# VectorE's order in one place of a two-layer cross-attention kernel

**Profile.** One profiled execution on the slowest core, in us unless ns is written; L12 is line 12 of the kernel. 1 busy time (PEld: TensorE's weight loads), 2 busy tenths in 40 slices (PEclk: granted clock), 3 DMA queues, 4 the chain that ended last, 5 costly groups with the idle time before them and its releaser, 6 DMA issues.

```text
span 1321.6 us, 29147 instructions
## 1 busy us (share of the span) xinstructions
PE 1220.9 (92%) x9280; PEld 1066.1 (81%) x9280; DVE 861.8 (65%) x1618; ACT 932.0 (71%) x3309; POOL 489.9 (37%) x554
## 2 busy tenths in 40 slices
PE   3599999999999999999999999999999999999997
PEld 2578888878888888888888888888888888889876
DVE  4566766667756667766666766666766676766662
ACT  4277677677677777777677677677776778677675
POOL 3244333344334344343344333344333334333322
PEclk8699999999999999999999999999999999999999
DMA  7222122212122222122222122222122221122100
GB/s 266 76 69 71 44 88 79 79 63 66 60 87 80 79 75 65 50 87 79 79 81 65 42 87 80 79 75 76 39 87 79 83 83 63 42 84 87 57 1 17
DMA packets 56019, 97.41 MB, mean 74 GB/s; under 512 B 12652, under 2 KB 43116, under 8 KB 55928
## 3 DMA queue, kind: packets, MB, share of 16 engines
q0 software_dynamic: 9216, 50.34, 11.8%
q1 hardware_dynamic: 46712, 46.21, 11.6%
HBM read 80.25 MB, written 16.28 MB: 73 GB/s over the span
## 4 chain that ended last, share of the span: by engine, by line
PE 83%; DVE 11%; issue 3%; DMA 1%; ACT 1%; POOL 0%; SPq 0%; POOLq 0%; ACTq 0%
PE turn_ps L855 21%; PE turn_ps L991 13%; PE score_ps L855 12%; PE c_ps L975 11%; PE g_ps L917 9%; PE pT_ps L962 7%; PE g_ps L855 7%; DVE prod L642 3%; PE turn_ps L879 2%; DVE q_lo L598 1%; DVE wn L636 1%; DVE neg_max L695 1%; DVE rden L632 1%; DVE rsum L699 1%; DVE w L618 1%
## 5 line engine op out<-in xcount | busy, mean ns | idle before, releaser
L345 POOL TENSOR_TENSOR probs<-probs,rsum 128x480 f32<-128x480 f32 x256 | 252.7, 987 | 735.8 <-DVE rsum L699 735.4
L475 ACT ACTIVATE probs<-score_ps,neg_max 128x120 f32<-128x120 f32 x1024 | 357.1, 375 | 51.5 <-DVE neg_max L695 51.3
L475 ACT ACTIVATION_READ_ACCUMULATOR probs<-score_ps,neg_max 128x1 f32 x1024 | 227.0, 222 | 0.1
L467 ACT ACTIVATE q_hi<-turn_ps 128x512 fp32r<-128x512 f32 x128 | 76.8, 600 | 181.3 <-PE turn_ps L855 181.0
L695 DVE TENSOR_REDUCE neg_max<-score_ps 128x4 f32<-128x480 f32 x256 | 165.6, 647 | 51.6 <-PE score_ps L855 49.4
L962 PE MATMUL pT_ps<-ident,probs 128*120 128x128 f32 x1024 | 159.4, 278 | 35.2 <-ACT pT_sb L485 24.1
L485 ACT ACTIVATE pT_sb<-pT_ps 120x512 f32<-120x512 f32 x256 | 155.1, 606 | 44.8 <-PE pT_ps L962 43.8
L962 PEld LDWEIGHTS pT_ps<-ident,probs 128*120 128x120 f32 x1024 | 111.4, 137 | 78.2 <-POOL probs L345 56.4
L855 PE MATMUL score_ps<-k_hi,q_hi 128*128 128x240 f32 x512 | 151.1, 295 | 21.6 <-DVE q_lo L598 20.1
L975 PE MATMUL c_ps<-pT_sb,v_sb 120*64 120x256 f32 x1024 | 148.8, 414 | 3.5 <-ACT pT_sb L485 1.5
L991 PE MATMUL turn_ps<-w1o_hi,c_hi 128*128 128x256 f32 x512 | 148.9, 291 | 1.9 <-DVE c_lo L598 1.4
(11 more groups left out here) (103 smaller groups left out, 3033.5 us busy)
## 6 DMA issues: line engine op xcount, KB each, us to landing
xT_in<-in_xT SPq DMA_DIRECT2D x32, 256.0 KB, 2.6
x_in<-in_x SPq DMA_DIRECT2D x32, 256.0 KB, 3.3
out<-y SPq DMA_DIRECT2D x32, 256.0 KB, 2.2
kv_table<-kv SPq DMA_DIRECT2D x32, 240.0 KB, 2.4
ctxT_in<-in_ctxT SPq DMA_DIRECT2D x32, 120.0 KB, 2.5
ctx_in<-in_ctx SPq DMA_DIRECT2D x32, 120.0 KB, 3.5
v_sb<-in_w1v SPq DMA_DIRECT2D x1, 1024.0 KB, 7.8
near<-in_w1q SPq DMA_DIRECT2D x1, 1024.0 KB, 10.0
```

Source lines behind the costliest of these rows:

```text
L345: pool.tensor_tensor(p, p, rsum[:, g % 4, :].unsqueeze(2).broadcast_to([P, HG, CTX]), ALU.mult).then_inc(norm_done, 1)
L467: act.activation(q_hi[k % 2][:, :, :].rearrange("p a n -> p (a n)"), turn_ps[BANK[f"q_{k}"]][:, :], ACT.Copy).then_inc(q_hi_done, 1)
L475: last = act.activation(probs[g % 4][:, h, :], score_ps[g % 2][:, h * CTX:(h + 1) * CTX], ACT.Exp, bias=neg_max[:, g % 4, h:h + 1], accum_ ...
```

**Old kernel.**

- time, median of 3 runs: 1323.93 us (1321.42 to 1324.82)
- the profiled execution's time: 1323.49 us
- its span: 1321.6 us
- TensorE (PE) busy: 1220.9 us, 92%
- ScalarE (ACT) busy: 932.0 us, 71%
- VectorE (DVE) busy: 861.8 us, 65%
- GpSimd (POOL) busy: 489.9 us, 37%
- chain that ended last: PE 83%, DVE 11%, issue 3%
- mean granted TensorE clock: 0.973

**Task.**

```python
# layer 0
w = jnp.square(jax.nn.relu(scores))
w = jnp.where(mask, w, 0.0)                       # |position - index| <= 1
denom = jnp.maximum(w.sum(-1, keepdims=True), EPS_DEN)
out = jnp.einsum('bhqk,bhkd->bhqd', w / denom, v)
x = x_tokens + out @ Wo.T
# layer 1
scores = jnp.einsum('bhqd,bhkd->bhqk', q, k)
attn = jax.nn.softmax(scores.astype(jnp.float32), axis=-1)
ctx = jnp.einsum('bhqk,bhkd->bhqd', attn, v)
return hidden_states + ctx @ wo
```

**Modification.** The two calls `maxima(b, 5)` and `q_low(b, 3)` are taken from behind `recip(b, 4)` and from behind `value_products0(s, u, 0)` and put in front of `recip(b, 3)` and of `weights_inverted(s)`. No instruction is added or removed, and no other engine's order is touched.

```diff
                     weights_summed(s)
                 if back:
+                    maxima(b, 5)
                     recip(b, 3)
                 if front:
                     weights_guarded(s)
+                if back:
+                    q_low(b, 3)
+                if front:
                     weights_inverted(s)
                     weights_normed(s)
                 if back:
                     recip(b, 4)
-                    maxima(b, 5)
                 if front:
                     value_products0(s, u, 0)
-                if back:
-                    q_low(b, 3)
-                if front:
                     pair_sum0(s, 0)
```

**Estimate beforehand.** VectorE's chain of waits, with TensorE waiting there, was taken to bound the changed stretch; 31 batches x 1.2 us = 37 us gave 1361 us, plus 5 us for TensorE's clock gave 1366 us, range 1346 to 1390.

**Outcome.** The edit cost 5.3% of the run time.

The changed kernel takes 1393.88 us (median of 4 runs, 1392.78 to 1394.86) where the kernel before takes 1324.38 us beside it; the ratio is 1.0529, with a 95% interval of 1.0511 to 1.0548. That is 69.5 us more, or 2.2 us for each of the 31 batches that have both a `front` and a `back`.

The account below looks back on a forecast made before the run.

Parts of the forecast that it names:

- the pauses': TensorE's waits in the changed stretch: 1.2 us more a batch, 31 x 1.2 = 37 us, giving 1361 us.
- The main cause: VectorE's queue: low part can't start before 631.4, group 4's reciprocal moves from 630.99 to about 633.0, score product 1.0 to 1.2 us later.
- The gain that was sought: Score product's idle before the last queries' low part: starting that earlier would, taken alone, give back 0.63 us.
- first term: TensorE's clock after the pause: a longer pause should let it fall in more batches; 5 us, up to 25 possible.
- second term: GpSimd's product of group 4: begins 0.24 us after the reciprocal, takes 0.99 us, until 634.2; group 4's transposes follow at about 634.25.

**Why the prediction was wrong.**

The kernel was forecast to get slower, to 1366 us in a range of 1346 to 1390 us. It got slower, to 1393.9 us, just above the range. The wait was forecast in the right place; two terms of the sum were too small, the clock's by 20 us and the pauses' by 9 us.

- **The main cause.** The low part was forecast to hold, on VectorE's ordered queue, the reciprocal of group 4 behind ScalarE's high part, and with it GpSimd's product, group 4's transposes and the next score product. It does: VectorE stood still for 0.91 us in front of the low part, and group 4's reciprocal came 1.58 us later. With group 4's reciprocal put back in front of the low part, and all else of the change kept, the kernel took 1314.6 us, not 1393.9 us. With only the low part moved it took 1389.0 us, with only the maximum moved 1333.0 us, against 1323.0 us before.
- **The gain that was sought.** The score product waited 0.63 us a batch for the low part. That wait went away as forecast; but it ended behind other waits, and those grew by more.
- **The failed step, first term: "TensorE's clock adds to it ... I put 5 us on this".** It measured about 25 us: TensorE was busy 25.6 us longer with the same instructions. At the longer pause or just behind it the granted clock fell to 0.50 in every middle batch (29 of 29), where before it fell in 12 of 29. A fall costs 1.3 us in the kernel before (40.3 against 38.95 us a batch). The forecast had seen one batch with a fall and one without and took the present mix as nearly settled; the batches of the whole trace should have been counted, and the price of a fall in each of the 17 remaining batches, 17 x 1.3 = 22 us, taken as the likely case once the pauses nearly doubled.
- **The failed step, second term: GpSimd's product of group 4 "takes 0.99 us".** It took 1.67 us. The maximum that used to stand between group 4's reciprocal and VectorE's value product of layer 0 was gone, so the value product started 0.13 us ahead of GpSimd's, and GpSimd's paid; in the kernel before, GpSimd's started first and the value product paid, with 1.41 us in place of 0.96 us. With only the low part moved, so that the maximum stood between them again, GpSimd's took 0.98 us. In part this was made good: with no product of GpSimd beside them the weights took 0.26 us, not 0.63 us, so that group 4's reciprocal came 1.6 us later and not 2.0 us later. TensorE's pauses went from 1.66 to 3.14 us a batch, 1.48 us more, or 46 us over 31 batches, where 1.2 us and 37 us were forecast. Yet the right duration would not have given the right sum: with the low part moved alone GpSimd's product took 0.98 us, much as assumed, and the kernel still took 1389.0 us. There TensorE waited 0.64 us for another of VectorE's low parts in two of three batches, and the clock fell in all 29 again.
- **The range.** 46 us and about 25 us are 71 us; measured were 69.5 us. The forecast named 25 us for the clock as possible, but beside the 37 us that still gives only 1386 us; the range had no room for a slower GpSimd product.

The Trainium skill, "SBUF — State Buffer", section "SBUF: two separate sides", has a rule that bears on the second term: a VectorE instruction with two SBUF inputs and a GpSimd instruction that reads SBUF want the same pair of ports, and whichever starts first keeps it for its whole duration. The traces agree in both directions: 1.67 us for GpSimd's where the value product began first, 1.42 us for the value product where GpSimd's began first. They look like turns taken. In the first case the value product ended at 662.80 + 0.96 = 663.76 us and GpSimd's at 662.93 + 1.67 = 664.60 us, 0.84 us behind it; in the latter GpSimd's product ended at 669.05 + 0.98 = 670.03 us and the value product at 669.43 + 1.42 = 670.85 us, 0.82 us behind it.

**What to carry to other kernels.**

Before an instruction that waits is moved up in an ordered queue, look at when its input is written and what short instructions stand behind it: a reciprocal of 0.17 us, for which GpSimd and through it TensorE wait, must not end up behind a wait of 0.9 us. Here moving the waiting instruction up cost 69.5 us with the feeder behind it and nothing with the feeder ahead of it; that this kernel was even 8.4 us faster than the one before came from the clock and was not foreseen. And an instruction between two others may decide which of two engines pays when they meet in SBUF; see who starts first once it is gone. Count the batches with and without a clock fall over the whole trace before putting a price on a longer pause.

**What the runs showed of the hardware.**

The sum of TensorE's pauses in a batch does not tell how often its clock falls. With pauses of 0.25 + 0.78 + 0.63 us it fell in 12 of 29 batches; with 0.81 + 1.30 us in 11 of 29; with 0.81 + 2.33 us and with 0.26 + 2.20 us in all; but with 0.81 + 0.78 us, a score product, and another 0.60 us it fell in none, so that this kernel, with group 4's reciprocal in front of the moved low part, is 0.8% faster than the one before although each batch has 0.5 us more of pauses. The Trainium skill, "TensorE: Matmul & The Clock Gate", section "Part 1: The HAM clock gate", says that the clock is set by how busy TensorE has been recently; that the pauses of 2.20 and 2.33 us brought a fall in all 29 batches agrees with it. Why the last pattern, whose pauses sum to 2.19 us, never brought one was not settled: both the place of the pauses and the length of the batch differ, and no run held one of them fixed.

In the changed kernel GpSimd's 0.68 us extra for each product of group 4 were not seen as idle time of GpSimd, but only as a longer instruction: a busy share alone (GpSimd 37% before, 36% after) would have hidden it. The group of its products alone shows it (252.7 us before, 273.4 us after).
